# Layer 1's finish with channels on partitions, and p's two column parities side by side in HBM

### Which function is being tuned?

```python
x = x + _L0_conv_ref(_gn(x), ...)
x = x + _L1_conv_ref(_gn(x), ...)

def _L1_conv_ref(z, ...):
    zn = _sparse_norm(z, alpha_in, beta_in)
    a = sigmoid(_lin(zn, W_ga, b_ga)) * _lin(zn, W_la, b_la)
    b = sigmoid(_lin(zn, W_gb, b_gb)) * _lin(zn, W_lb, b_lb)
    k = jnp.einsum('bitc,bjtc->bijc', a, b)
    kn = _sparse_norm(k, alpha_o, beta_o)      # one mean and one variance over all of k
    return sigmoid(_lin(zn, W_go, b_go)) * _lin(kn, W_lo, b_lo)
```

### What was edited?

Layer 1 alone is changed. The product of each channel is now computed with the row index on the output's partitions and the two column parities one after the other; it is stored per channel and half of the rows in 1 KB runs to a new scratch, k_scratch[channel, row, parity, column pair]. The finish loads blocks of 16 rows from it in 512-byte runs straight into channels on partitions, so the copies and the transposes before the projection are gone. The projection takes one matmul of 512 columns per group with the weights as the stationary operand, scaled by the norm; the bias and the shift are one column, added per partition. The gate takes three matmuls of 512 columns, and its bias goes into ScalarE's sigmoid. GpSimd adds the two f16 halves of x, VectorE makes gate times projection and adds scaled x, and four transposes bring the result back to rows, which ScalarE evicts to the output blocks. The loads of the scratch begin when all stores and products are done; before, the first block was loaded in pieces as the last quarter ended.

```diff
@@ stores and loads (SyncE) @@
-                    sp.dma_start(p_dram[:, ds(at_pair, 1), :],
-                                 st[:, pair % 2].rearrange("p n e -> p (n e)").unsqueeze(1)
-                                 ).then_inc(p_stored[pair % 2], 16)
+                        for e in range(2):
+                            c = q * CHUNK + (2 * pair + e)
...
+                            for h in range(2):
+                                sp.dma_start(k_dram[ds(c, 1), h * P:(h + 1) * P, :, :].rearrange("c m q p -> m c (q p)"),
+                                             st1[:, pair % 2, e, h * ROWS:(h + 1) * ROWS].unsqueeze(1)
+                                             ).then_inc(p_stored[pair % 2], 16)
...
+                    def load_k(b):
+                        s = b % PS1
+                        for q in range(2):
+                            sp.dma_start(kt[q * CH:(q + 1) * CH, s, :].rearrange("c (r p) -> c r p", p=P),
+                                         k_dram[:, b * PR1:(b + 1) * PR1, q, :]
+                                         ).then_inc(kt_in[s], 16)
+
+                    for s in range(2):
+                        sp.wait_ge(p_stored[s], 16 * (CH // 4) * 5)
+                    sp.wait_ge(ein_done, 2 * CH)
+                    for b in range(PS1):
+                        load_k(b)
+                    for b in range(NB1):
+                        if b + PS1 < NB1:
+                            sp.wait_ge(z1_done, (b + 1) * PG1)
+                            load_k(b + PS1)
+                        sp.wait_ge(ob_ready, (b + 1) * PG1)
+                        sp.dma_start(out_tok[:, b * PR1:(b + 1) * PR1, :],
+                                     ob[:, b % PS1].rearrange("p (r m) -> p r m", m=ROW)
+                                     ).then_inc(ob_stored[b % PS1], 16)
@@ product of a channel (TensorE) @@
-                        for jq in range(2):
+                        for h in range(2):
+                            dst = PS[:, 4 + c % 4, h * ROWS:(h + 1) * ROWS]
                             for kq in range(2):
-                                last = mm(PS[:, 4 + c % 4, jq * ROWS:(jq + 1) * ROWS],
-                                          ab[:, kq, 2 * c + 1, jq::2], ab[:, kq, 2 * c, :], kq == 0, kq == 1)
+                                a, b = ab[:, kq, 2 * c, :], ab[:, kq, 2 * c + 1, :]
+                                if layer == 0:
+                                    last = mm(dst, b[:, h::2], a, kq == 0, kq == 1)
+                                else:
+                                    last = mm(dst.rearrange("m (q p) -> m q p", q=2), a[:, h * P:(h + 1) * P],
+                                              b.rearrange("k (p q) -> k q p", q=2), kq == 0, kq == 1)
@@ finish of layer 1 (TensorE) @@
+                    for step in range(NG + 2):
+                        g = step
+                        if g < NG:
+                            if g % PG1 == 0:
+                                pe.wait_ge(kt_in[g // PG1 % PS1], 32 * (g // PG1 // PS1 + 1))
+                            reached(pe, y1_done, g - 1)
+                            mm(PS[:, 4 + g % 2, :], EFF[:, E_Z:E_N],
+                               kt[:, g // PG1 % PS1, g % PG1 * BANK:(g % PG1 + 1) * BANK]).then_inc(z1_done, 1)
+                        g = step + 2
+                        if AHEAD <= g < NG:
+                            pe.wait_ge(gate1_ready, g - 3)
+                            project_gate(g)
+                        g = step - 2
+                        if 0 <= g < NG:
+                            pe.wait_ge(o_done, g + 1)
+                            reached(pe, ob_ready, g - 1)
+                            for r in range(GR):
+                                last = nc.tensor.transpose(PS[:, 6 + g % 2, r * P:(r + 1) * P],
+                                                           x1sum[:, g % 4, r * P:(r + 1) * P], ident)
+                            last.then_inc(back_done, 1)
+                    break
@@ project_gate in layer 1 @@
+                        bank, hi, lo = PS[:, g % 4, :], w_hi[:, E_G:E_Z], w_lo[:, E_G:E_Z]
+                        mm(bank, hi, half(g, 0), True, False)
+                        mm(bank, lo, half(g, 0), False, False)
+                        mm(bank, hi, half(g, 1), False, True).then_inc(gate1_done, 1)
@@ finish of layer 1 (ScalarE) @@
+                            act.wait_ge(gate1_done, g + 1)
+                            reached(act, o_done, g - 3)
+                            nc.scalar.activation(gate1[:, k % 4], PS[:, k % 4, :], ACT.Sigmoid,
+                                                 bias=T[:, 32:33], scale=T[:, 28:29]).then_inc(gate1_ready, 1)
...
+                        act.wait_ge(back_done, g + 1)
...
+                        nc.scalar.activation(ob[:, s, k % PG1 * BANK:(k % PG1 + 1) * BANK], PS[:, 6 + k % 2, :],
+                                             ACT.Copy).then_inc(ob_ready, 1)
@@ finish of layer 1 (GpSimd) @@
+            def x1_sum(g, k):
+                reached(pool, back_done, g - 3)
+                nc.gpsimd.tensor_tensor(x1sum[:, k % 4], half(g, 0), half(g, 1), ALU.add).then_inc(x1sum_done, 1)
@@ finish of layer 1 (VectorE) @@
+                    def outputs(g, k):
+                        dve.wait_ge(z1_done, g + 1)
+                        dve.wait_ge(gate1_ready, g + 1)
+                        V.scalar_tensor_tensor(gate1[:, k % 4], PS[:, 4 + k % 2, :], col(34), gate1[:, k % 4],
+                                               ALU.add, ALU.mult).then_inc(y1_done, 1)
+                        dve.wait_ge(x1sum_done, g + 1)
+                        dve.wait_ge(y1_done, g + 1)
+                        V.scalar_tensor_tensor(x1sum[:, k % 4], x1sum[:, k % 4], col(24), gate1[:, k % 4],
+                                               ALU.mult, ALU.add).then_inc(o_done, 1)
```

More of the change, by code:

```diff
@@ L52 @@
 AHEAD = 4
+PR1 = 16
+PG1 = PR1 // GR
+PS1 = 4
+NB1 = ROWS // PR1
 SPREAD_LAG = 5
@@ L93, in build @@
     p_dram = nc.dram_tensor("p_scratch", [P, CH // 2, 2 * ROWS * 2], f32, kind="Internal").ap()
+    k_dram = nc.dram_tensor("k_scratch", [CH, ROWS, 2, P], f32, kind="Internal").ap()
     p_blocks = p_dram.rearrange("p c (q r e) -> p (c q) (r e)", q=2, e=2)
@@ L238, in build @@
         msk_done_v = sem("msk_done_v")
-        gate_bias_added = sem("gate_bias_added")
+        kt_in = [sem(f"kt_in{s}") for s in range(PS1)]
+        gate1_done = sem("gate1_done")
+        gate1_ready = sem("gate1_ready")
+        z1_done = sem("z1_done")
+        y1_done = sem("y1_done")
+        x1sum_done = sem("x1sum_done")
+        o_done = sem("o_done")
+        back_done = sem("back_done")
+        ob_ready = sem("ob_ready")
+        ob_stored = [sem(f"ob_stored{s}") for s in range(PS1)]
         prod_done = [sem(f"prod_done{layer}") for layer in range(2)]
@@ L367, in _ @@
                         store_pair(q, pair)
+                if layer == 1:
+                    for pair in range(CHUNK // 2):
+                        store_pair(NQ - 1, pair)
+                    def load_k(b):
[17 more added lines that the diff above has]
+                                     ).then_inc(ob_stored[b % PS1], 16)
+                    for s in range(PS1):
+                        sp.wait_ge(ob_stored[s], 16 * (NB1 // PS1))
+                    break
                 first_pieces = {0: (0, 16), 2: (16, 36), 4: (36, 56)}
@@ L396, in _ @@
                             slot = 2 * s + h
-                            row = sp.snap(b2 * (2 * BR) + (slot * HR + (HS * HR if layer == 0 else 0)))
+                            row = sp.snap(b2 * (2 * BR) + (slot * HR + HS * HR))
                             p_row = sp.snap(b2 * (2 * BR) + (s * BR + 2 * BR))
[L399 to L408, removed]
+                            groups = sp.snap(b2 * (2 * BG) + ((slot + 1) * HG))
+                            tiles = sp.snap(b2 * (2 * BG) + ((s + 1) * BG))
+                            sp.wait_ge(x1tr_done, groups)
+                            load_rows(row, slot)
                             if h == 0:
@@ L412, in _ @@
                                 load_p(p_row, s)
[L413 to L422, removed]
+                sp.wait_ge(xadd_done, NG)
+                sp.dma_start(brow1[0:2, :], bias1).then_inc(brow1_in, 16)
         @block.tensor
@@ L581, in project_gate @@
                 def project_gate(g):
-                    for r in range(GR):
-                        last = rows_times(PS[:, g if g < AHEAD else g % 2, :], g, r, E_G)
-                    last.then_inc(g_done, 1)
+                    if layer == 0:
+                        for r in range(GR):
+                            last = rows_times(PS[:, g if g < AHEAD else g % 2, :], g, r, E_G)
+                        last.then_inc(g_done, 1)
+                    else:
+                        bank, hi, lo = PS[:, g % 4, :], w_hi[:, E_G:E_Z], w_lo[:, E_G:E_Z]
+                        mm(bank, hi, half(g, 0), True, False)
```

(163 more changed lines are left out.)

79 lines of the change are left out of this document (32 added, 47 removed).

### Where does the old version spend its time?

How to read it: one execution, slowest core, us unless ns; L and a number is a source line. 1 busy time by engine, 2 the same in 40 slices (tenths; PEclk the granted TensorE clock), 3 DMA queues, 4 the chain that set the end, 5 groups by cost and what they waited for, 6 DMA issues and landing times.

```text
span 1175.3 us, 38412 instructions
## 1 busy us (share of the span) xinstructions
PE 1060.9 (90%) x15477; PEld 899.3 (77%) x15482; DVE 847.4 (72%) x1436; ACT 643.1 (55%) x1005; POOL 330.2 (28%) x287
## 2 busy tenths in 40 slices
PE   4569888579999999979999977999999997999997
PEld 4433333258898988968999966888988886999997
DVE  5635988976876868679888887445354544899997
ACT  4546565355666656566776653545454444544443
POOL 0000634487190826417777740000000000000000
PEclk9989999869999999989999987999999999999999
DMA  9920000000303021299998600030211208989973
GB/s 271 289 67 9 0 1 0 1 2 3 145 4 125 22 91 57 74 236 243 199 207 193 144 1 3 4 144 5 108 40 62 85 21 220 182 186 200 203 180 109
DMA packets 242327, 121.50 MB, mean 103 GB/s; under 512 B 134788, under 2 KB 233476, under 8 KB 242184
## 3 DMA queue, kind: packets, MB, share of 16 engines
q1 hardware_dynamic: 242184, 119.34, 40.4%
HBM read 68.99 MB, written 50.33 MB: 102 GB/s over the span
## 4 chain that ended last, share of the span: by engine, by line
PE 78%; DVE 9%; issue 3%; SPq 3%; POOL 2%; DMA 2%; ACT 2%; DVEq 0%; POOLq 0%; another core or an unknown queue 0%; ACTq 0%
PE PS L428 71%; PE PS L656 5%; SPq L316 3%; PE PS L688 2%; DMA AB<-x 2%; DVE AB L1120 1%; POOL XT_ALL L883 1%; POOL AB L302 1%; DVE XT_ALL L1141 1%; DVE XT_ALL L1326 1%; DVE WK L1177 0%; DVE REC L1318 0%; PE PS L442 0%; DVE T L974 0%; DVE S L1225 0%
## 5 line engine op out<-in xcount | busy, mean ns | idle before, releaser
L428 PE MATMUL PS<-EFF,XT_ALL 64*128 64x64 f16 (+1 forms) x11136 | 396.4, 202 | 6.8 <-POOL XT_ALL L883 3.6
L428 PEld LDWEIGHTS PS<-EFF,XT_ALL 64*128 64x128 f16 (+1 forms) x11136 | 364.4, 97 | 41.6 <-issue 15.1
L428 PE MATMUL PS<-AB 128*128 128x256 f32 (+2 forms) x1221 | 313.9, 407 | 30.6 <-ACT AB L760 10.6
L428 PEld LDWEIGHTS PS<-AB 128*128 128x128 f32 (+2 forms) x1226 | 227.9, 188 | 113.5 <-ACT AB L760 28.8
L788 ACT ACTIVATE WK<-PS,T 128x512 f32<-128x512 f32 x256 | 175.4, 687 | 144.1 <-PE PS L428 132.5
L302 POOL TENSOR_TENSOR AB<-WK,MS 128x512 f32 x96 | 130.7, 1391 | 105.5 <-DVE WK L1177 105.3
L1182 DVE TENSOR_TENSOR AB<-PS,WK 128x512 f32 x128 | 87.4, 690 | 63.6 <-ACT WK L788 62.9
L883 POOL TENSOR_TENSOR XT_ALL<-AB,XT_ALL 128x512 f32 (+1 forms) x59 | 69.8, 1191 | 178.8 <-DVE XT_ALL L1141 168.6
L1177 DVE TENSOR_TENSOR WK<-PS,WK 128x512 f32<-128x512 f32 x128 | 86.8, 689 | 31.2 <-ACT WK L788 24.3
L1199 DVE BATCH_NORM_STATS2 REC<-WK 128x512 f32 x64 | 44.4, 694 | 76.9 <-ACT WK L809 76.9
L843 ACT ACTIVATE WK<-PS,T 128x512 f32<-128x512 f32 x64 | 49.7, 779 | 86.2 <-PE PS L656 86.2
(11 more groups left out here) (187 smaller groups left out, 1436.2 us busy)
## 6 DMA issues: line engine op xcount, KB each, us to landing
AB<-x SPq DMA_DIRECT2D x64, 512.0 KB, 7.0
p_scratch<-WK SPq DMA_DIRECT2D x64, 512.0 KB, 2.6
AB<-p_scratch SPq DMA_DIRECT2D x58, 512.0 KB, 7.3
out<-AB SPq DMA_DIRECT2D x16, 1024.0 KB, 5.6
AB<-p_scratch SPq DMA_DIRECT2D x4, 640.0 KB, 5.8
RAW<-w SPq DMA_DIRECT2D x2, 256.0 KB, 2.7
AB<-spread SPq DMA_DIRECT2D x1, 512.0 KB
AB<-p_scratch SPq DMA_DIRECT2D x2, 256.0 KB, 3.2
```

The lines of the kernel that those rows point to most:

```text
L428: return nc.tensor.matmul(dst, lhsT, rhs, start=start, stop=stop)
```

### What were the times without the change?

| | us |
|---|---|
| median of 3 runs | 1178.67 (1177.79 to 1178.84) |
| profiled execution, its own time | 1177.06 |
| its span in the profile | 1175.3 |
| TensorE busy | 1060.9 (90%) |
| VectorE busy | 847.4 (72%) |
| ScalarE busy | 643.1 (55%) |
| GpSimd busy | 330.2 (28%) |

### What did the forecast say?

The prediction took layer 1's finish to be bound by TensorE, busy without a gap, with VectorE nearly as full. Sum: 1178.7 - 44 + 10 = 1144.7 us, predicted as 1145 us, range 1131 to 1168.

### Did it help?

New time over old: 0.9706, so faster.

The changed kernel takes 1143.38 us (median of 4 runs, 1143.22 to 1146.13) against 1178.76 us for the kernel before in the same comparison; the ratio is 0.9706, 95% interval 0.9689 to 0.9723. The forecast was 1145 us.

The account below looks back on a forecast made before the run.

Parts of the forecast that it names:

- TensorE's part of the step: Layer 1's finish: removing 12 of 24 half-precision blocks saves 0.69 us, a step of 1.97 us; 64 steps save 44 us.
- VectorE as the next limit: Layer 1's finish: VectorE, nearly as full before at 36.68 of 40 us, stays below the new 1.97 us step.
- The sizes on VectorE: Layer 1's finish: VectorE keeps two operations of about 0.75 us per step.
- Transfers: Layer 1's finish: 33.6 MB at 280 GB/s need 120 us against TensorE's 126; 5 us allowed.
- The feared slow loads into 64 partitions: Finish: loads mixed with stores run at 160 GB/s, 210 us instead of 173, ending near 1218; 0.10 for slower.
- The products: Layer 1's channel products stay at 1.67 us a channel; four stores replacing one per pair cost 1 us.
- The start of the finish: Layer 1's finish starts some 3 us later, since the first block waits for the last store.
- a longer pipeline at the end: End of layer 1's finish: a longer pipeline adds 1 us.

### Why was the prediction right?

The main cause of the 35.4 us: in layer 1's finish TensorE works without a gap, and the change takes 0.72 us of its 2.66 us per group away. At that rate 64 groups take 46 us less; the whole finish, with its slower start and end, took 44.9 us less, and costs elsewhere took some 10 us of it back. Putting the same twelve blocks of 128 columns back on TensorE in the changed kernel, with nothing else altered, brought the step back to 2.66 us and the time to 1188.1 us.

- **TensorE's part of the step.** The forecast took the removed blocks at 0.69 us, a step of 1.97 us and 44 us in all. Measured: 1.945 us, and 44.9 us by the traces. The mechanism held: TensorE had no gap, so its shorter work became a shorter step. The price of the blocks was what a projection of 0.84 us, priced from the products' matmuls, left of the step; by the old kernel's timeline the projection took 0.89 us and the blocks 0.66 (bias 0.22, restoring x 0.44). The step came out shorter than forecast all the same, since the wider matmuls gave 0.03 at the projection and 0.02 at the gate, which the forecast did not have: two small errors that nearly cancel.
- **VectorE as the next limit.** It was only checked that the new VectorE work stays below the step. That check mattered more than the text made of it: with TensorE's blocks cut alone in the old kernel the step stopped at 2.46 us, bound by VectorE, and only 13.1 us were won; cutting VectorE's copies alone won nothing (1178.61 us against 1179.02); both won 33.7 us. The change pays because it lightens both engines.
- **The sizes on VectorE were off, without effect.** Two operations of about 0.75 us were forecast; the changed kernel has 0.74 and 1.16. With GpSimd's sum left out the second took 0.751 us and the time was 1143.6 us, so that did not show in the total, but VectorE, 37.81 of 40 us busy in the changed kernel, has little margin left.
- **Transfers.** 5 us were allowed for them; the steady part shows none. Loads and stores together moved at 257 GB/s with TensorE busy 40.00 of 40 us. The feared slow loads into 64 partitions did come, where they run alone: from 1010 to 1020 us, before the first store of output was issued at 1022, they moved at 191 GB/s, the old reload alone at 218, and x, in 512-byte runs into 128 partitions, at 271 to 289. In the steady part this cost nothing: after the first block TensorE did not wait for a load again. Whether the 64 partitions or the order in HBM makes the loads slow was not tested. Nor was the old finish's 200 GB/s a limit: with its 256-byte runs kept and the work of both engines cut, loads and stores moved at 246.
- **The products: the term that was too small.** The forecast held a product at 1.67 us a channel, with 1 us for more stores. By neighbouring evictions a channel took 1.73 us before and 1.81 after, 5.5 us in all. With the second operand read contiguously and the stores as they are, it took 1.73 us again and the kernel 1137.74 us. The step that failed was to look only at the number of columns and not at the order in which they are read.
- **The start of the finish.** 3 us were forecast, since the first block now waits for the last store; 5.0 were measured. The last stores take 1.82 us and then the first block 7.64 us, behind which three more blocks are queued at once. The block decides, but with little to spare: the norm's numbers, which the first projection needs too, were ready 9.7 us after the last eviction (6.1 before), the block 11.7 us after it. With GpSimd's sum left out they were ready after 7.3 us, and the finish started no earlier (11.9 us after the eviction, 11.8 in the changed kernel). Earlier loads alone could win back about 2 of the 5 us. In the 10 us from 1000 TensorE was busy 2.78 us, and the granted clock fell to 0.50, its level of 1.2 GHz, where it had been 1.00.
- **The sum.** 10 us of costs were forecast: 5 for transfers, 3 for the start, 1 for the products and 1 for a longer pipeline at the end. The traces show 0 + 5.0 + 5.5 + 0.8 = 11.3, where the 0.8 is the last store; the pipeline's own end lies within the 44.9. That the total came within 2 us of the forecast rests on the size of the gain being right and on two wrong terms, transfers and products, that nearly cancel: that part was luck. With the old amount of TensorE work put back into the changed kernel, its span was 11.1 us longer than that of the kernel before, in agreement with the 11.3; by the medians it was 9.1 us, since the profiled execution of the kernel before lay 1.7 us below its median.

### What carries over to other kernels?

Where an engine works without a gap, price a change by the parts of its step from start to start, and do the same at once for the engine that stands next: here TensorE's cut alone would have been worth 13.1 of the 33.7 us that both cuts gave, and VectorE's alone nothing. A new layout has its price where the data are made, not only where they are used: here in the order in which the products read their second operand (5.6 us) and in a finish whose loads can no longer begin before the last store (5.0 us). A transfer rate read where the transfers are not the limit is no ceiling: 200 GB/s became 246 with nothing changed but the engines' work. Putting removed work back into the new kernel, into a bank that is overwritten, is a clean test of what the gain is.

### What did the runs show of the hardware?

**VectorE beside GpSimd.** The timeline of the changed kernel, VectorE's second operation of two groups and then GpSimd's sum in the same stretch:

```profile
1013.04 0.75 DVE L1340 SCALAR_TENSOR_TENSOR WK<-WK,T 128x512 f32<-128x512 f32 x1
...
1016.63 1.18 DVE L1340 SCALAR_TENSOR_TENSOR WK<-WK,T 128x512 f32<-128x512 f32 x1
```

```profile
1016.11 1.16 POOL L1014 TENSOR_TENSOR WK<-XT_ALL 128x512 f32<-128x512 f16 x1 [0.79 <-PE PS L711]
```

The operation, with two inputs in SBUF, takes 0.75 us while GpSimd is idle and mostly 1.18, up to 1.31, where it starts while GpSimd's sum is running; VectorE's first operation, with one input in PSUM, stays at 0.74, but it always starts before the sum. The small operations before the finish show the difference better. GpSimd's first four sums run from 1000.04 to 1004.51 us; the last line is the last operation in the kernel without GpSimd's sum:

```profile
1000.04 4.47 POOL L1014 TENSOR_TENSOR WK<-XT_ALL 128x512 f32<-128x512 f16 x4 [304.16 <-DMA k_scratch<-WK]
...
1002.99 0.16 DVE L1323 TENSOR_SCALAR T<-PS 128x1 f32<-128x1 f32 x1 [0.68 <-PE PS L466]
...
1003.41 0.16 DVE L1052 RECIPROCAL T<-T 128x1 f32<-128x1 f32 x1 [0.27 <-ACT T L800]
1003.61 0.91 DVE L1053 SCALAR_TENSOR_TENSOR T<-T 128x1 f32<-128x1 f32 x1
```

```profile
1002.60 0.16 DVE L1039 SCALAR_TENSOR_TENSOR T<-T 128x1 f32<-128x1 f32 x1
```

Beside GpSimd the operation that reads PSUM and the reciprocal, with one input in SBUF, keep their 0.16 us; the one with two inputs in SBUF takes 0.91 in place of 0.16 and ends when GpSimd's fourth sum ends. The Trainium skill says on the page "SBUF — State Buffer", section "Who interferes with whom", that a VectorE instruction with two SBUF inputs contends with a GpSimd instruction that reads SBUF, and one with at most one SBUF input does not; the trace agrees, with 0.91 us beside GpSimd for an operation of the first kind and 0.16 for two of the second. It is the one that starts second that pays here: with the removed TensorE work put back, VectorE's second operation starts before the sum and keeps 0.75 us, and the sum takes 1.31 us where it took 1.155.

**Every second column as the moving operand.** Four f32 matmuls of 256 columns with the moving operand taken in two runs of 128 at a distance of two elements took 1.81 us, and 1.73 us contiguously, 5% more. The Trainium skill's page "SBUF — State Buffer", in the section "Door 1: The DMA port swizzle", counts strides of up to 4 f32 elements as free in SBUF. Here the two strided runs cost 0.09 us a channel; whether the stride or the break between the runs costs it was not separated, so no run here shows whether a stride of two is free for TensorE.
